# Attention kernel: the prologue's loads in whole rows on two queues, all its rests on VectorE, the deviation read from the bank

## The chip, the cores and the metric

One Trainium2 chip, 8 NeuronCores, one launch. Each core computes one of the eight images and talks to no other. The metric is the device time of the slowest core in microseconds (us). Engines: TensorE (PE), VectorE (DVE), ScalarE (ACT), GpSimd (POOL), and SyncE (SP), which here only issues transfers.

## The reference

Two attention layers over x, 8 images of 512 channels by 32 x 32 pixels, float32, 8 heads of 64. Only the first layer has a group norm ahead of it, and its prologue is what the change touches.

```python
xn  = group_norm(x, 32 groups, eps 1e-6) * gn_w + gn_b          # layer 0 only
qkv = einsum('oc,bct->bot', qkv_w, xn) + qkv_b
w   = softmax(einsum('bct,bcs->bts', q * scale, k * scale), -1)  # scale = 64 ** -0.25 each
h   = einsum('bts,bcs->bct', w, v)
x1  = (x + proj_w @ h + proj_b) / sqrt(2)
# layer 1: the same attention with weights of its own, no norm, no division:
out = x1 + w_proj @ attention(x1) + b_proj
```

## The kernel before, in words

A core holds its image as `acc`: 128 partitions x 4 chunks of channels (`KC`) x 1024 pixels, float32, 2 MB. Projections run on TensorE in a format of fewer mantissa bits (fp32r). To keep precision each operand is split into a rounded part `HI` and a rest `LO` (value minus rounded part), and a product is three matmuls: HI x HI, HI x LO, LO x HI. x's parts are in `xs[:, HI or LO, chunk, pixels]`, those of the weights in `w_q`, `w_k`, `w_v`, `w_o`. A "half" is 512 of the 1024 pixels.

The prologue, in the order of the work:
- SyncE issues x as 8 half-row transfers (256 KB each) in the order of the chunks, then four weight tiles (`FIRST_W`: w_k, w_q, and two of w_v, 256 KB each, put into the idle buffer `probs_t0`), then four small tables (`bias`, `gnw`, `gnb`, `obias`; all count on the semaphore `params`), then two more weight stages.
- GpSimd builds constants. VectorE takes the statistics of each half row in the order of the chunks (L616 to L618, two instructions for a chunk once both its halves have landed), merges them (L624), and TensorE averages over the groups with a small matmul (L397). VectorE copies the group mean out of the bank (L635), subtracts it from the channel means (L639), squares, adds the channel variance; a second small matmul (L403) gives the group variance; VectorE adds eps (L654), GpSimd raises to -0.5 (L771), and VectorE forms the coefficients `coef_a` (L661) and `coef_b` (L663, L665), then scales two bias tables (L700, L701).
- ScalarE rounds the four first weights (L511). GpSimd makes their rests (L760): w_k and w_q right behind its -0.5 power, w_v's two after its rests of x.
- For each half of x VectorE writes the four rounded chunks (`split_first`, L669); ScalarE writes the normalised x unrounded into the idle buffer `probs_blocks0` under the name `raw` (L507); the rests, raw minus rounded, are made by GpSimd for chunks 0 and 1 (L755) and by VectorE for chunks 2 and 3 (L680).
- TensorE waits for these with `x_hi` and `x_split` and runs three groups of 12 matmuls (L312): k half 0, q half 0, k half 1. In a k group all eight matmuls on rounded x come first, the four on rests last, chunks in the order 0, 2, 1, 3. ScalarE moves each group out of its bank (L462). Then the first scores (L344), which need all three, start the main loop.

Every engine has its instruction order written out by hand; each waits only on semaphores. The main loop over 32 steps a layer (scores, maximum, exponential, scaling, transposition, attention, projections) is the same before and after, and so is the boundary between the layers, where GpSimd still makes half of the rests of x.

The lines between the landing of x and the second small matmul:

```python
for c in range(KC):
    dve.wait_ge(acc_ready[c], 32)
    channel_stats(2 * c)
    channel_stats(2 * c + 1)
channel_moments()
group_mean()
deviation()
```

Of the kernel before, what the change touches and what calls it, by code (L numbers as in the profile page):

```python
# [11 lines left out]
P = 128  # L12
# [71 lines left out]
def build(nc, x, w, b, gn, pb, y):  # L84
# [9 lines left out]
    with ExitStack() as ctx:  # L94
# [60 lines left out]
        stage_used = [sem(f"stage_used{i}") for i in range(2)]  # L155
        w_hi = sem("w_hi")
        w_ready = {n: sem(f"w_ready_{n}") for n in "qkvo"}
        acc_ready = [sem(f"acc_ready{c}") for c in range(KC)]
# [84 lines left out]
        def _(sp):  # L243

            for c in range(KC):
                for half in range(2):
                    sp.dma_start(acc[:, c, halves[half]], x[c * P:(c + 1) * P, halves[half]]).then_inc(acc_ready[c], 16)
            for n, (kind, pair) in enumerate(FIRST_W):
                sp.dma_start(first_w(n).rearrange("p k m -> p (k m)"), w[pair, :, KINDS.index(kind), :]).then_inc(w_first[n], 16)
            sp.dma_start(bias[:], b.rearrange("t p j -> p t j")).then_inc(params, 16)  # L250
            sp.dma_start(gnw[:], gn[0]).then_inc(params, 16)
            sp.dma_start(gnb[:], gn[1]).then_inc(params, 16)
            sp.dma_start(obias[:], pb.rearrange("l p c -> p l c")).then_inc(params, 16)
            for n in range(2):
# [183 lines left out]
        def _(act):  # L438
# [69 lines left out]

            def round_w(kind, pair, source):

                nc.scalar.activation(w_tile(kind, pair, HI), source, ACT.Copy).then_inc(w_hi, 1)  # L511

            def next_stage(n):

                act.wait_ge(stage_used[n % 2], 1).then_inc(stage_used[n % 2], -1)
                load_stage(act, n + 2)

            for n, (kind, pair) in enumerate(FIRST_W):

                act.wait_ge(w_first[n], 16)  # L520
                round_w(kind, pair, first_w(n))

# [6 lines left out]
            for layer in range(LAYERS):  # L529
                before = BETWEEN  # L530
                for step in range(STEPS):
# [10 lines left out]
                    for n, kind, pair, at in passes(layer):  # L542
                        if at == step:

                            act.wait_ge(stage_ready[n % 2], 16).then_inc(stage_ready[n % 2], -16)
                            round_w(kind, pair, stage[n % 2][:])
                    before = steps[layer][step]
# [14 lines left out]
        def _(dve):  # L562
# [67 lines left out]

            def group_mean():

                dve.wait_ge(to_dve, 1).then_inc(to_dve, -1)
                n = bank[0, ("norm", "mean")]
                own(nc.vector.tensor_copy(gmean[:], ps_m[n][:, 0:2 * KC].rearrange("p (c s) -> p c s", s=2)[:, :, 0]))  # L635
                dve.sem_inc(small_free[n], 1)

            def deviation():
                nc.vector.tensor_tensor(cvar[:], moments[:, :, 0], gmean[:], ALU.subtract).then_inc(dve_own, 1)  # L639

# [17 lines left out]
            def coefficients():  # L658

                dve.wait_ge(rstd_ready, 1)  # L660
                nc.vector.tensor_tensor(coef_a[:], rstd[:], gnw[:], ALU.mult).then_inc(dve_own, 1)  # L661
                last_step()
                nc.vector.tensor_tensor(coef_b[:], gmean[:], coef_a[:], ALU.mult).then_inc(dve_own, 1)  # L663
                last_step()
                nc.vector.tensor_tensor(coef_b[:], gnb[:], coef_b[:], ALU.subtract).then_inc(coef_ready, 1)  # L665

# [10 lines left out]
            def rest_x(layer, half, c, source):  # L677

                dve.wait_ge(x_hi, hi_count(layer, half, c))
                nc.vector.tensor_tensor(xs[:, LO, c, halves[half]], source[:, c, halves[half]], xs[:, HI, c, halves[half]].bitcast(F32), ALU.subtract).then_inc(x_split[half][1], 1)  # L680

# [4 lines left out]
            for c in range(KC):  # L686

                dve.wait_ge(acc_ready[c], 32)
                channel_stats(2 * c)
                channel_stats(2 * c + 1)  # L690
            channel_moments()
            group_mean()
            deviation()
            deviation_squared()
            channel_variance()
            group_variance()

            dve.wait_ge(params, 64)
            coefficients()
            own(nc.vector.tensor_scalar(bias[:, :, 0], bias[:, :, 0], SCALE, None, ALU.mult))  # L700
            own(nc.vector.tensor_scalar(obias[:, 0, :], obias[:, 0, :], oscale[:, 0:1], None, ALU.mult))  # L701
            for half in range(2):
                for c in range(KC):
                    split_first(half, c)
                for c in range(KC // 2, KC):

                    dve.wait_ge(x_ready[1], 1).then_inc(x_ready[1], -1)
                    rest_x(0, half, c, raw)
            for layer in range(LAYERS):
                before = []  # L710
# [30 lines left out]
        def _(pool):  # L741
# [41 lines left out]
            inverse_root()  # L783
            for n, (kind, pair) in enumerate(FIRST_W[:2]):
                rest_w(kind, pair, first_w(n))
            for half in range(2):
                for c in range(KC // 2):

                    pool.wait_ge(x_ready[0], 1).then_inc(x_ready[0], -1)
                    rest_x(0, half, c, raw)  # L790
            for n, (kind, pair) in enumerate(FIRST_W[2:]):
# [63 lines left out]
```

## Time and profile before

| | |
|---|---|
| median of 3 runs | 495.32 us (494.28 to 495.69) |
| the profiled execution | 495.4 us |
| its span, slowest core (7) | 493.7 us |
| spans of the cores | 487.8 to 493.7 us |
| busy, share of the span | PE 91%, DVE 75%, PEld 59%, ACT 51%, POOL 45% |
| first matmul of a projection starts | 21.99 us |
| first scores start | 35.09 us |

The span runs from the first to the last instruction of a core; the device time has 1.7 us more. Busy shares are averages over stages with different limits. "DVEq", "POOLq", "PEq" and "issue" as releasers mean that the engine waited in its own instruction stream for a semaphore. Where the start of an instruction plus its duration passes the next one's start, the two overlap in the engine's pipeline. PE and PEld are TensorE's matmuls and its weight loads.

### The profile page before, as it was taken

The page shows a single profiled execution, that of the slowest core. Times are in us where ns is not written, and L with a number is a line of the kernel's source. Part 1 is how long each engine was busy: PE and PEld are TensorE (multiplying, and loading weights), DVE is VectorE, ACT ScalarE, POOL GpSimd, SP SyncE. Part 2 cuts the span into 40 slices and gives each one's busy share as a digit, 9 for nine tenths or more (in the row PEclk, how much of TensorE's full clock was granted, in tenths as well). Part 3 has the DMA queues.
Part 4 walks back from the last instruction along what each step waited for, and adds up shares of the span by engine and source line. Part 5 has one row for each costly group of instructions (what it writes and reads, how often), then busy time and mean ns, then how long its engine had stood idle before and what let it go on. Part 6 is the DMA issues. An engine that isn't in the chain of part 4 may idle for free. (4 is left out here: it accounts for less than half of the span.)

```text
span 493.7 us, 8504 instructions; the slowest of 8 cores (487.8 to 493.7 us)
## 1 busy us (share of the span) xinstructions
PE 450.3 (91%) x2756; PEld 293.5 (59%) x2756; DVE 372.1 (75%) x496; ACT 252.4 (51%) x437; POOL 220.9 (45%) x211
## 2 busy tenths in 40 slices
PE   0389999999999999988999999999999999988995
PEld 0257767666565565544876766666656566544584
DVE  4675776888888885888765577688888888788842
ACT  1535565555545554544543556555544555354464
POOL 1542454545544552654332445554554554345321
PEclk9999999999999999988999999999999999998899
DMA  8400588997978897888700058779787777477763
GB/s 187 112 1 1 118 192 169 207 211 167 206 176 186 168 212 160 198 182 196 161 2 1 22 145 202 178 177 224 186 201 172 171 185 176 115 176 168 177 172 106
DMA packets 32171, 76.08 MB, mean 154 GB/s; under 512 B 10112, under 2 KB 11136, under 8 KB 32128
## 3 DMA queue, kind: packets, MB, share of 16 engines
q1 hardware_dynamic: 28384, 68.73, 59.1%
q10 hardware_dynamic: 3744, 6.82, 7.6%
q8 instruction: 22, 0.36, 0.3%
q14 instruction: 21, 0.17, 0.1%
HBM read 10.51 MB, written 2.10 MB: 26 GB/s over the span
## 5 line engine op out<-in xcount | busy, mean ns | idle before, releaser
L750 POOL TENSOR_SCALAR probs<-probs,row_inv 128x1024 f32<-128x1024 f32 x120 | 134.7, 1123 | 210.0 <-POOLq L749 108.8
L571 DVE TENSOR_REDUCE neg_max<-ps_scores 128x1 f32<-128x1024 f32 x128 | 155.2, 1213 | 85.1 <-DVEq L570 84.6
L454 ACT ACTIVATE probs<-ps_scores,neg_max 128x1024 f32<-128x1024 f32 x120 | 134.3, 1119 | 137.6 <-ACTq L450 137.1
L587 DVE STREAM_TRANSPOSE probs_blocks<-probs 128x1024 f32<-128x1024 f32 x120 | 146.8, 1223 | 0.0
L344 PE MATMUL ps_scores<-k_heads,q_heads 64*128 64x512 f32 x512 | 132.0, 635 | 14.4 <-ACT probs L454 7.4
L375 PE MATMUL ps_small<-probs_t,v_pixels 128*64 128x256 f32 x1024 | 117.4, 383 | 0.8 <-PEq L284 0.8
L375 PEld LDWEIGHTS ps_small<-probs_t,v_pixels 128*64 128x64 f32 x1024 | 72.8, 137 | 36.1 <-issue 1.6
L344 PEld LDWEIGHTS ps_scores<-k_heads,q_heads 64*128 64x128 f32 x512 | 45.2, 189 | 66.1 <-issue 47.3
L390 PEld LDWEIGHTS ps_small<-o_hi,w_o 128*128 128x128 f32 x256 | 44.6, 193 | 41.9 <-issue 41.9
L390 PE MATMUL ps_small<-o_hi,w_o 128*128 128x256 f32 x256 | 62.9, 310 | 1.2 <-PEq L284 1.1
L312 PE MATMUL ps_small<-xs,w_k 128*128 128x512 f32 x192 | 50.0, 409 | 7.1 <-DVE xs L669 6.0
L597 DVE TENSOR_TENSOR acc<-ps_small,acc 128x512 f32<-128x512 f32 x64 | 42.4, 663 | 12.9 <-DVEq L595 12.7
L326 PEld LDWEIGHTS ps_small<-w_v,xs 128*128 128x128 f32 x384 | 47.0, 191 | 6.2 <-issue 6.1
L326 PE MATMUL ps_small<-w_v,xs 128*128 128x256 f32 x384 | 49.0, 285 | 0.0
L312 PEld LDWEIGHTS ps_small<-xs,w_k 128*128 128x128 f32 x192 | 36.2, 195 | 19.0 <-DVE xs L669 7.4
L312 PE MATMUL ps_small<-xs,w_q 128*128 128x512 f32 x192 | 46.8, 393 | 0.0
L312 PEld LDWEIGHTS ps_small<-xs,w_q 128*128 128x128 f32 x192 | 35.3, 188 | 10.0 <-issue 3.0
L390 PE MATMUL ps_small<-o_lo,w_o 128*128 128x256 f32 x128 | 36.6, 286 | 0.0
L766 POOL TENSOR_TENSOR o_lo<-o_sum,o_hi 128x256 fp32r<-128x256 f32 x32 | 24.0, 749 | 15.2 <-POOLq L765 15.2
L390 PEld LDWEIGHTS ps_small<-o_lo,w_o 128*128 128x128 f32 x128 | 24.9, 195 | 0.0
L454 ACT ACTIVATION_READ_ACCUMULATOR probs<-ps_scores,neg_max 128x1 f32 x120 | 23.3, 194 | 0.0
L576 DVE RECIPROCAL row_inv<-row_sum 128x1 f32<-128x1 f32 x128 | 19.0, 148 | 3.0 <-ACT probs_blocks L454 2.6
(64 smaller groups left out, 236.7 us busy)
## 6 DMA issues: line engine op xcount, KB each, us to landing
probs_t<-probs_blocks SPq DMA_DIRECT2D x480, 128.0 KB, 3.0
w_stage<-w ACTq DMA_DIRECT2D x26, 256.0 KB, 5.0
acc<-x SPq DMA_DIRECT2D x8, 256.0 KB, 6.1
probs_t<-w SPq DMA_DIRECT2D x4, 256.0 KB, 9.0
y<-acc SPq DMA_DIRECT2D x4, 256.0 KB, 2.1
y<-acc SPq DMA_DIRECT2D x8, 128.0 KB, 1.9
w_stage<-w SPq DMA_DIRECT2D x2, 256.0 KB, 5.6
bias<-b SPq DMA_DIRECT2D x1, 12.0 KB, 8.5
```

Source lines behind the costliest of these rows:

```text
L312: last = nc.tensor.matmul(out[:], wt[kind][:, wl, k, :], xs[:, xl, k, halves[half]], start=n == 0, stop=n == len(terms) - 1)
L326: last = nc.tensor.matmul(out[:, i * 256:(i + 1) * 256], xs[:, xl, k, pixels], wv[:, wl, k, :], start=m == 0, stop=m == len(terms) - 1)
L344: last = nc.tensor.matmul(ps_s[(first + h) % SLOTS][:, halves[half]], qs[rows, p % 2, qb * P:(qb + 1) * P], ks[rows, p % 2, halves[half]], ...
L375: last = nc.tensor.matmul(out[h * D:(h + 1) * D, 0:256], vst[:, p, c, h * D:(h + 1) * D], pt[quarter % 2][:, :, c, h, :].rearrange("p a (b ...
L390: last = nc.tensor.matmul(out[:, i * 256:(i + 1) * 256], wo[p % 2][:, wl, 2 * part + i, :], o[:, quarter % 2, :], start=n == 0, stop=n == 2)
L454: nc.scalar.activation(probs_of(layer, u), ps_s[n % SLOTS][:], ACT.Exp, bias=neg_max[:, u % 2:u % 2 + 1], accum_out=row_sum[:, u % 2:u % 2 ...
L571: nc.vector.tensor_reduce(neg_max[:, u % 2:u % 2 + 1], ps_s[(2 * layer * STEPS + u) % SLOTS][:], AX_X, ALU.max, negate=True).then_inc(max_ ...
L576: nc.vector.reciprocal(row_inv[:, u % 8:u % 8 + 1], row_sum[:, u % 2:u % 2 + 1]).then_inc(inv_ready, 1)
L587: done = nc.vector.transpose(blocks[g % 3][:, :, :, u % 2, u // 2 % 2, :].rearrange("p t c i -> p c t i"), probs_of(layer, u).rearrange("p ...
L597: add = nc.vector.tensor_tensor(at, ps_m[n][:].rearrange("p (c q) -> p c q", c=2), at, ALU.add)
L750: nc.gpsimd.tensor_scalar(probs_of(layer, u), probs_of(layer, u), row_inv[:, u % 8:u % 8 + 1], 1.0, ALU.mult, ALU.mult).then_inc(probs_rea ...
L766: nc.gpsimd.tensor_tensor(o_lo[:, quarter % 2, :], o_sum[:, quarter % 2, :], o_hi[:, quarter % 2, :].bitcast(F32), ALU.subtract).then_inc( ...
```

## The change

SyncE issues chunks 0 and 1 of x as whole rows (512 KB each) and the first weights right behind them; ScalarE issues chunks 2 and 3 and the small tables on its own queue, ahead of its first rounding. VectorE waits for one landing a chunk. The deviation is computed from the bank itself, and the copy of the group mean comes after the variance's last instruction. VectorE makes the rests of w_k (ahead of its wait for the group variance) and w_q (behind the four roundings of half 0) and all rests of x; the two bias scalings move behind the roundings of half 0. GpSimd makes none of these rests, waits on `first_split` until VectorE is through with them, and then makes the two of w_v. ScalarE's first two roundings signal `w_first_hi` instead of `w_hi`.

```diff
--- before.py
+++ after.py
@@ -154,6 +154,8 @@
         stage_ready = [sem(f"stage_ready{i}") for i in range(2)]
         stage_used = [sem(f"stage_used{i}") for i in range(2)]
         w_hi = sem("w_hi")
+        w_first_hi = sem("w_first_hi")
+        first_split = sem("first_split")
         w_ready = {n: sem(f"w_ready_{n}") for n in "qkvo"}
         acc_ready = [sem(f"acc_ready{c}") for c in range(KC)]
         acc_done = sem("acc_done")
@@ -242,15 +244,10 @@
         @block.sync
         def _(sp):
 
-            for c in range(KC):
-                for half in range(2):
-                    sp.dma_start(acc[:, c, halves[half]], x[c * P:(c + 1) * P, halves[half]]).then_inc(acc_ready[c], 16)
+            for c in range(KC // 2):
+                sp.dma_start(acc[:, c], x[c * P:(c + 1) * P, :]).then_inc(acc_ready[c], 16)
             for n, (kind, pair) in enumerate(FIRST_W):
                 sp.dma_start(first_w(n).rearrange("p k m -> p (k m)"), w[pair, :, KINDS.index(kind), :]).then_inc(w_first[n], 16)
-            sp.dma_start(bias[:], b.rearrange("t p j -> p t j")).then_inc(params, 16)
-            sp.dma_start(gnw[:], gn[0]).then_inc(params, 16)
-            sp.dma_start(gnb[:], gn[1]).then_inc(params, 16)
-            sp.dma_start(obias[:], pb.rearrange("l p c -> p l c")).then_inc(params, 16)
             for n in range(2):
                 load_stage(sp, n)
 
@@ -506,19 +503,25 @@
 
                 nc.scalar.activation(raw[:, c, halves[half]], acc[:, c, halves[half]], ACT.Identity, bias=coef_b[:, c:c + 1], scale=coef_a[:, c:c + 1]).then_inc(x_ready[late(c)], 1)
 
-            def round_w(kind, pair, source):
-
-                nc.scalar.activation(w_tile(kind, pair, HI), source, ACT.Copy).then_inc(w_hi, 1)
+            def round_w(kind, pair, source, signal):
+
+                nc.scalar.activation(w_tile(kind, pair, HI), source, ACT.Copy).then_inc(signal, 1)
 
             def next_stage(n):
 
                 act.wait_ge(stage_used[n % 2], 1).then_inc(stage_used[n % 2], -1)
                 load_stage(act, n + 2)
 
+            for c in range(KC // 2, KC):
+                act.dma_start(acc[:, c], x[c * P:(c + 1) * P, :]).then_inc(acc_ready[c], 16)
+            act.dma_start(gnw[:], gn[0]).then_inc(params, 16)
+            act.dma_start(gnb[:], gn[1]).then_inc(params, 16)
+            act.dma_start(bias[:], b.rearrange("t p j -> p t j")).then_inc(params, 16)
+            act.dma_start(obias[:], pb.rearrange("l p c -> p l c")).then_inc(params, 16)
             for n, (kind, pair) in enumerate(FIRST_W):
 
                 act.wait_ge(w_first[n], 16)
-                round_w(kind, pair, first_w(n))
+                round_w(kind, pair, first_w(n), w_first_hi if n < 2 else w_hi)
 
             act.wait_ge(coef_ready, 1)
             for half in range(2):
@@ -543,7 +546,7 @@
                         if at == step:
 
                             act.wait_ge(stage_ready[n % 2], 16).then_inc(stage_ready[n % 2], -16)
-                            round_w(kind, pair, stage[n % 2][:])
+                            round_w(kind, pair, stage[n % 2][:], w_hi)
                     before = steps[layer][step]
                 for key in before + END_A:
                     take(layer, key)
@@ -628,15 +631,16 @@
 
                 dve.wait_ge(dve_own, 1).then_inc(dve_own, -1)
 
-            def group_mean():
+            def deviation():
 
                 dve.wait_ge(to_dve, 1).then_inc(to_dve, -1)
+                nc.vector.tensor_tensor(cvar[:], moments[:, :, 0], ps_m[bank[0, ("norm", "mean")]][:, 0:2 * KC].rearrange("p (c s) -> p c s", s=2)[:, :, 0],
+                                        ALU.subtract).then_inc(dve_own, 1)
+
+            def keep_group_mean():
+
                 n = bank[0, ("norm", "mean")]
-                own(nc.vector.tensor_copy(gmean[:], ps_m[n][:, 0:2 * KC].rearrange("p (c s) -> p c s", s=2)[:, :, 0]))
-                dve.sem_inc(small_free[n], 1)
-
-            def deviation():
-                nc.vector.tensor_tensor(cvar[:], moments[:, :, 0], gmean[:], ALU.subtract).then_inc(dve_own, 1)
+                nc.vector.tensor_copy(gmean[:], ps_m[n][:, 0:2 * KC].rearrange("p (c s) -> p c s", s=2)[:, :, 0]).then_inc(small_free[n], 1)
 
             def deviation_squared():
                 last_step()
@@ -662,7 +666,8 @@
                 last_step()
                 nc.vector.tensor_tensor(coef_b[:], gmean[:], coef_a[:], ALU.mult).then_inc(dve_own, 1)
                 last_step()
-                nc.vector.tensor_tensor(coef_b[:], gnb[:], coef_b[:], ALU.subtract).then_inc(coef_ready, 1)
+                own(nc.vector.tensor_tensor(coef_b[:], gnb[:], coef_b[:], ALU.subtract))
+                dve.sem_inc(coef_ready, 1)
 
             def split_first(half, c):
 
@@ -677,7 +682,14 @@
             def rest_x(layer, half, c, source):
 
                 dve.wait_ge(x_hi, hi_count(layer, half, c))
-                nc.vector.tensor_tensor(xs[:, LO, c, halves[half]], source[:, c, halves[half]], xs[:, HI, c, halves[half]].bitcast(F32), ALU.subtract).then_inc(x_split[half][1], 1)
+                part = 1 if layer else late(c)
+                nc.vector.tensor_tensor(xs[:, LO, c, halves[half]], source[:, c, halves[half]], xs[:, HI, c, halves[half]].bitcast(F32), ALU.subtract).then_inc(x_split[half][part], 1)
+
+            def rest_first_w(n):
+
+                kind, pair = FIRST_W[n]
+                dve.wait_ge(w_first_hi, n + 1)
+                nc.vector.tensor_tensor(w_tile(kind, pair, LO), first_w(n), w_tile(kind, pair, HI).bitcast(F32), ALU.subtract).then_inc(w_ready[kind], 1)
 
             nc.vector.memset(oscale[:, 0:1], 2.0 ** -0.5)
             own(nc.vector.memset(oscale[:, 1:2], 1.0))
@@ -685,27 +697,31 @@
                 dve.sem_inc(small_free[n], 1)
             for c in range(KC):
 
-                dve.wait_ge(acc_ready[c], 32)
+                dve.wait_ge(acc_ready[c], 16)
                 channel_stats(2 * c)
                 channel_stats(2 * c + 1)
             channel_moments()
-            group_mean()
             deviation()
             deviation_squared()
             channel_variance()
+            keep_group_mean()
+            rest_first_w(0)
             group_variance()
 
             dve.wait_ge(params, 64)
             coefficients()
-            own(nc.vector.tensor_scalar(bias[:, :, 0], bias[:, :, 0], SCALE, None, ALU.mult))
-            own(nc.vector.tensor_scalar(obias[:, 0, :], obias[:, 0, :], oscale[:, 0:1], None, ALU.mult))
             for half in range(2):
                 for c in range(KC):
                     split_first(half, c)
-                for c in range(KC // 2, KC):
-
-                    dve.wait_ge(x_ready[1], 1).then_inc(x_ready[1], -1)
+                if half == 0:
+                    rest_first_w(1)
+                    own(nc.vector.tensor_scalar(bias[:, :, 0], bias[:, :, 0], SCALE, None, ALU.mult))
+                    own(nc.vector.tensor_scalar(obias[:, 0, :], obias[:, 0, :], oscale[:, 0:1], None, ALU.mult))
+                for c in range(KC):
+
+                    dve.wait_ge(x_ready[late(c)], 1).then_inc(x_ready[late(c)], -1)
                     rest_x(0, half, c, raw)
+            dve.sem_inc(first_split, 1)
             for layer in range(LAYERS):
                 before = []
                 for step in range(STEPS):
@@ -781,13 +797,7 @@
                                     pattern=[[per_group, P // per_group], [0, per_group]], channel_multiplier=-1).then_inc(const_ready, 1)
             own(nc.gpsimd.memset(power[:], -0.5))
             inverse_root()
-            for n, (kind, pair) in enumerate(FIRST_W[:2]):
-                rest_w(kind, pair, first_w(n))
-            for half in range(2):
-                for c in range(KC // 2):
-
-                    pool.wait_ge(x_ready[0], 1).then_inc(x_ready[0], -1)
-                    rest_x(0, half, c, raw)
+            pool.wait_ge(first_split, 1)
             for n, (kind, pair) in enumerate(FIRST_W[2:]):
                 rest_w(kind, pair, first_w(2 + n))
             for layer in range(LAYERS):
```

## Rows read from the trace of the kernel before

**Rows 1.** The page, busy time of each engine, share of the span, instructions

```profile
PE 450.3 (91%) x2756; PEld 293.5 (59%) x2756; DVE 372.1 (75%) x496; ACT 252.4 (51%) x437; POOL 220.9 (45%) x211
```

**Rows 2.** Spans and granted clock of the cores

```profile
core 7: 493.7 us, clock 0.984
```

**Rows 3.** Timeline of PE, core 7: start, duration, instructions, idle time before and releaser

```profile
21.99 3.10 PE L312 MATMUL ps_small<-xs,w_k 128*128 128x512 f32 x6 [5.85 <-DVE xs L669]
25.29 2.52 PE L312 MATMUL ps_small<-xs,w_k 128*128 128x512 f32 x6 [0.20 <-DVE xs L669]
27.65 2.92 PE L312 MATMUL ps_small<-xs,w_q 128*128 128x512 f32 x12
30.41 2.65 PE L312 MATMUL ps_small<-xs,w_k 128*128 128x512 f32 x11
33.75 0.47 PE L312 MATMUL ps_small<-xs,w_k 128*128 128x512 f32 x1 [0.69 <-PEq L308]
35.09 1.99 PE L344 MATMUL ps_scores<-k_heads,q_heads 64*128 64x512 f32 x8 [0.87 <-ACT k_heads L462]
...
39.83 3.03 PE L326 MATMUL ps_small<-w_v,xs 128*128 128x256 f32 x24
```

**Rows 4.** Timeline of DVE, core 7

```profile
4.68 1.29 DVE L618 BATCH_NORM_STATS2 stats<-acc 128x6 f32<-128x512 f32 x2 [3.73 <-DMA acc<-x]
8.45 4.07 DVE L618 BATCH_NORM_STATS2 stats<-acc 128x6 f32<-128x512 f32 x6 [2.48 <-DMA acc<-x]
...
14.10 0.16 DVE L635 COPY gmean<-ps_small 128x4 f32<-128x4 f32 x1 [1.01 <-DVEq L633]
14.50 0.16 DVE L639 TENSOR_TENSOR cvar<-moments,gmean 128x4 f32<-128x4 f32 x1 [0.24 <-DVEq L566]
...
16.29 0.16 DVE L654 TENSOR_SCALAR rstd<-ps_small 128x4 f32<-128x4 f32 x1 [1.01 <-DVEq L652]
18.02 1.14 DVE L661 TENSOR_TENSOR coef_a<-rstd,gnw 128x4 f32<-128x4 f32 x1 [1.57 <-POOL rstd L771]
...
19.61 1.16 DVE L665 TENSOR_TENSOR coef_b<-gnb,coef_b 128x4 f32<-128x4 f32 x1
...
21.39 3.85 DVE L669 TENSOR_SCALAR xs<-acc,coef_a,coef_b 128x512 fp32r<-128x512 f32 x4 [0.15 <-DVEq L566]
```

**Rows 5.** Timeline of POOL, core 7

```profile
17.88 1.26 POOL L760 TENSOR_TENSOR w_k<-probs_t,w_k 128x512 fp32r<-128x512 f32 x1
19.49 1.26 POOL L760 TENSOR_TENSOR w_q<-probs_t,w_q 128x512 fp32r<-128x512 f32 x1 [0.35 <-POOLq L759]
...
29.89 1.48 POOL L760 TENSOR_TENSOR w_v<-probs_t,w_v 128x512 fp32r<-128x512 f32 x1
```

**Rows 6.** Timeline of ACT, core 7

```profile
0.79 1.28 ACT L511 ACT_TABLE_LOAD   x1 [0.79 <-PEq L849]
13.82 0.63 ACT L511 ACTIVATE w_k<-probs_t 128x512 fp32r<-128x512 f32 x1 [11.75 <-DMA probs_t<-w]
...
20.81 5.76 ACT L507 ACTIVATE probs_blocks<-acc,coef_b,coef_a 128x512 f32<-128x512 f32 x8 [4.07 <-DVE coef_b L665]
```

**Rows 7.** Single instructions of DVE in narrow windows of the timeline

```profile
21.85 0.54 DVE L669 TENSOR_SCALAR xs<-acc,coef_a,coef_b 128x512 fp32r<-128x512 f32 x1
...
22.30 1.51 DVE L669 TENSOR_SCALAR xs<-acc,coef_a,coef_b 128x512 fp32r<-128x512 f32 x1
...
25.76 0.68 DVE L680 TENSOR_TENSOR xs<-probs_blocks,xs 128x512 fp32r<-128x512 f32 x1
...
31.83 1.77 DVE L680 TENSOR_TENSOR xs<-probs_blocks,xs 128x512 fp32r<-128x512 f32 x1
```

**Rows 8.** The transfers of x (L247): issue ns min/median/max, starts; landing times

```profile
L247 SPq DMA_DIRECT2D acc<-x x8: 384/429/429, 0.8 to 4.1; - x8
...
DMA to landing us min/median/max: 3.3/6.1/7.1
```

**Rows 9.** Stretches of 0.5 us: engines, granted clock, DMA share, GB/s

```profile
4.50:5.00 0.50, 0.00 (x0) 0.00 (x0) 0.32 (x1) 0.00 (x0) 0.00 (x0) 1.00 0.42 16
...
8.50:9.00 0.50, 0.00 (x0) 0.00 (x0) 0.50 (x1) 0.00 (x0) 0.00 (x0) 1.00 1.02 377
...
11.50:12.00 0.50, 0.00 (x0) 0.00 (x0) 0.50 (x2) 0.00 (x0) 0.00 (x0) 1.00 0.00 0
```

## The prediction

> **What bounds the kernel now.** I read the shares first. TensorE is busy for 91% of the span [rows 1], and in the main loop nothing in this change touches it. So only what happens before the main loop can move, and the question is when TensorE gets its first scores. The time goes by the slowest core, core 7, whose span is 493.7 us at a mean granted clock of 0.984 [rows 2]; the profiled execution took 495.4 us, 0.1 above the median of the runs. All sums below are made on core 7 against 495.4.
>
> Then TensorE in the timeline. Its first projection matmul starts at 21.99, the last one that the scores need ends at 34.22, and the first scores start at 35.09 [rows 3]. Whatever moves 35.09 moves the end by as much, because the rest is a loop in which TensorE is never long idle.
>
> Going backwards through VectorE [rows 4]: the statistics of chunk 0 start at 4.68, then VectorE waits 2.48 us and runs the other six instructions without a break from 8.45 to 12.52. So what sets the end of the statistics is the landing of chunk 1 of x, not of chunk 3. Then a serial chain of tiny instructions: mean copied from the bank at 14.10, deviation at 14.50, variance read at 16.29, the two coefficients at 18.02 and 19.61, the first rounding of x at 21.39.
>
> Three things in this chain are dear. Both coefficient instructions with 4 elements per partition last 1.14 and 1.16 us where their like last 0.16 [rows 4]. They start while GpSimd makes the rests of w_k and w_q (17.88 and 19.49, 1.26 us each) and end with them [rows 5]. The same holds for x: a rounding lasts 0.54 alone and 1.51 beside a GpSimd rest, a rest on VectorE 0.68 alone and 1.77 beside one [rows 7]. And the matmuls of the first group go at 0.42 us each (six in 2.52 from 25.29), the next ones at 0.23 (twelve between 27.65 and 30.41) [rows 3].
>
> **The parts of the change, with the arrival of x left as it is.** Clock times are those of core 7's trace; from the second part on they leave out the 0.40 of the first, which is added at the end.
> - Deviation read from the bank: VectorE goes from 14.10 straight to what started at 14.50. Gain 0.40. The copy of the mean and the rest of w_k come behind the variance, in an idle stretch of 1.01 us [rows 4]: 0.16 + 0.68 = 0.84, cost nothing. Uncovered they would cost 0.84. The rest needs the rounded w_k, which is made at 13.82 to 14.45 [rows 6], against about 14.9 when VectorE asks.
> - GpSimd's two weight rests leave the chain. From 18.02 the coefficients follow each other at 0.32 us (the step from 14.50 to the next of its kind is 0.31): 18.02, 18.34, 18.66, and then the rounding of x, with the wait for VectorE's own last write, at about 19.0 instead of 21.39. The scalings of the two biases (0.7 us, of these 2.4) only move behind the roundings. Gain 2.4.
> - Half 0 of x on VectorE alone: four roundings, 0.46 us from start to start (21.39 to 21.85), to 20.8; rest of w_q 0.61; two bias instructions 0.7; then four rests at 0.61 from 22.1, the last done at 24.6. ScalarE's unrounded copies, eight in 5.76 us [rows 6], start at 19.0 and are ahead (fourth at 21.9). Before, the last of these rests was ready at 26.44 (25.76 plus 0.68 [rows 7]).
> - TensorE: first matmul at 19.6. Eight with the rounded x at 0.42, to 23.0; then the four with rests, the last when chunk 3 arrives at 24.7 to 25.0. So the first group ends at about 25.2 where it ended at 27.65: 2.45 gained. The q group and the second k group take 12 x 0.23 each: 30.7. Before, the last matmul of the second k group waited until 33.75 for a rest that lasted 1.77 beside GpSimd [rows 3, 7]; now half 1's rests are done at 28.9, ahead of need at 29.9. The group ends at 30.9 instead of 34.22. Gain at the scores: 3.3, the 2.4 of the chain included.
> - GpSimd now waits for the last rest (28.9) and then makes the two rests for w_v, 1.26 to 1.48 each with 0.35 between: done at about 32.2. Queued behind them are the scalings of the probabilities, first needed some 5 us after the scores. TensorE wanted w_v at 39.83 [rows 3], 4.74 after the first scores; with the scores at 31.8 that is 36.5. Hidden by about 4 us; cover gone, it would cost the excess over that.
> Sum of these: 0.4 + 3.3 = 3.7 us.
>
> The clock is the uncertain term in it. TensorE's step fell from 0.42 to 0.23 about 5 us after its first projection matmul; 5 us after 19.6 is 24.6, just as the first group ends. Were the low rate to last 2 us longer, about 1 us would be lost (bounds: 0 to 1; I take 0).
>
> **The arrival of x.** Before, all eight half rows stood in one queue, issued 0.8 to 4.1, landing 3.3 to 7.1 us after issue [rows 8]: the last at 11.15. Bytes came at 377 GB/s in good stretches and nearly stopped twice, at 4.5 and at 11.5 [rows 9], with issued transfers waiting; so the supply of data was the limit, not the issues. Now chunk 1 (behind chunk 0 on SyncE) shares the supply with chunks 2 and 3 on ScalarE's queue, and VectorE still takes the chunks as 0, 1, 2, 3, so all of 2 and 3 that comes ahead of 1 is of no use. Six statistics instructions, 4.07 us, follow the landing of chunk 1. Ahead it landed with 1.05 MB moved, at 8.45. If both queues share evenly all the way it lands with 2.1 MB moved, 11.15: 2.7 later. If ScalarE starts only after its table load (1.28 us from 0.79 [rows 6]), chunk 0 comes almost alone and chunk 1 with about 1.45 MB, which is 9.3 by the line between 8.45 and 11.15 (0.85 later), and chunk 3 then competes with the weights, which can hold the last statistics up to 1.8. I take the middle of 9.3 and 11.15, 10.2: 1.7 us later. The lower bound: the first half row landed at 4.1, and at 377 GB/s each further 0.26 MB takes 0.70; with the slow stretches gone all eight are in at 9.0 (chunk 1 0.5 later than 8.45, shared evenly) and 1.45 MB at 7.3 (1.1 earlier).
> The Trainium skill ("DMA: Bandwidth & Descriptors", Issuing engines are not separate DMA queues) speaks against this part: transfers issued by several engines run on the same 16 DMA engines and interleave, and a second issuer saves only issue time. By that rule alone the sum would be 3.7 - 2.7 = 1.0; by the row of the first wait on chunk 1 with nothing else changed it would be 3.7. No trace of before shows two queues at once in this stretch.
> The small parameter loads now come behind chunk 3 instead of behind the weights; they are wanted at 18, and before they came after all x as well. No cost. The first weights have two transfers less ahead of them; no gain, since the rests of w_k are made in VectorE's gap.
>
> **Forecast.** 495.4 - 3.7 + 1.7 = 493.4; with the 0.1 to the median, 493.3.
>
> **Rivals.**
> 1. The supply improves: whole contiguous rows and two queues fill the slow stretches. For it: VectorE stood idle for 2.48 us exactly over the slow stretch at 4.5 to 6 and the rate afterwards shows room. Against it: data was in flight there and just didn't come. Chunk 1 by 7.3 to 9.3: shift -1.1 to +0.9, time 490.5 to 492.5, the likelier half (both queues together) at 492.1. Chance 0.28.
> 2. Full even sharing, or chunk 1's tail caught in the second slow stretch: landing 11.15 to 12.3, shift 2.7 to 3.85, time 494.3 to 495.5, no change that can be measured. For it: with a limited supply nothing in the trace favours SyncE's queue, and ScalarE has nothing else to wait for ahead of its issues. Against it: its first work is the table load. Chance 0.24. By the page's rule above this would be the case.
> 3. Slower: chunk 1 lands after 13.7, so that the shift of over 5.2 outweighs 3.7 by the 1.5 us that count. Place: DMA queues, with small parameter packets and weights in the same rings. It decides from 12.2 on (8.45 + 3.7). The 2.1 MB would need 2.5 us more than before. Chance 0.04.
> 4. The rest of w_k holds the chain: it stands ahead of the variance, so if the rounded w_k came later than about 2.4 us behind the end of the statistics, each us costs one. With x early (rival 1) VectorE asks at 13.8 to 15.4 while w_k was rounded at 14.45: a few tenths. As a loss of over 1 us: chance 0.04, time about 494.5.
> The forecast's own case: 0.40, with 492.5 to 494.3 as its range.
>
> **Range and chances.** 0.3% is 1.5 us, about what a measurement of this kernel can tell from no change; the line to "faster" is at 493.8. Faster: nearly all of rival 1 and three quarters of the forecast's case and a little of the others, 0.64. Same: 0.31. Slower: 0.05. The range goes from 491.0 (rival 1 without its last tenths) to 495.0 (inside rival 2).
>
> **What would show it.** The coefficients at 0.16 us each and 0.3 apart, no rounding of x above 0.6, first rounding 6.1 us (was 8.9) behind the end of the statistics, first scores 18.9 us behind it (was 22.6), the rests of w_v over long before TensorE's w_v matmuls. The arrival: the start of VectorE's third statistics instruction, 8.45 before; 10.2 is forecast, 9.0 or less is rival 1, above 11 rival 2. I am wrong if that start isn't where the shift comes from, if VectorE waits ahead of the rest of w_k, or if TensorE's low rate lasts into the q group.

## The result, and the profile after

The changed kernel takes 493.04 us (median of 8 runs) against 495.5 for the kernel before in the same comparison. The ratio is 0.9947, 95% interval 0.9927 to 0.9967: faster by 0.5%, or 2.6 us, within 1.6 to 3.6. Executions in which one die ran at a visibly lower clock, here one of 549.16 us, are left out of all ratios and of the medians of the experiments; without it this median is 492.94. The profiled execution took 492.83 us.

First the spans, then core 7, so that the rows stand beside those of before, all of which are core 7's.

```profile
core 4: 491.1 us, clock 0.987
...
core 7: 490.6 us, clock 0.989
```

VectorE of core 7, changed kernel (start, duration, instruction, idle time and releaser):

```profile
8.03 1.29 DVE L621 BATCH_NORM_STATS2 stats<-acc 128x6 f32<-128x512 f32 x2 [7.08 <-DMA acc<-x]
11.14 3.66 DVE L621 BATCH_NORM_STATS2 stats<-acc 128x6 f32<-128x512 f32 x6 [1.82 <-DMA acc<-x]
14.94 0.43 DVE L627 BATCH_NORM_AGGREGATE moments<-stats 128x2 f32<-128x12 f32 x4
16.38 0.16 DVE L637 TENSOR_TENSOR cvar<-moments,ps_small 128x4 f32<-128x4 f32 x1 [1.01 <-DVEq L636]
...
17.08 0.15 DVE L643 COPY gmean<-ps_small 128x4 f32<-128x4 f32 x1
17.15 0.68 DVE L692 TENSOR_TENSOR w_k<-probs_t,w_k 128x512 fp32r<-128x512 f32 x1
18.17 0.16 DVE L658 TENSOR_SCALAR rstd<-ps_small 128x4 f32<-128x4 f32 x1 [0.34 <-DVEq L656]
19.90 0.16 DVE L665 TENSOR_TENSOR coef_a<-rstd,gnw 128x4 f32<-128x4 f32 x1 [1.57 <-POOL rstd L787]
...
20.52 0.16 DVE L669 TENSOR_TENSOR coef_b<-gnb,coef_b 128x4 f32<-128x4 f32 x1
20.92 1.92 DVE L674 TENSOR_SCALAR xs<-acc,coef_a,coef_b 128x512 fp32r<-128x512 f32 x4 [0.24 <-DVEq L569]
...
28.40 2.49 DVE L686 TENSOR_TENSOR xs<-probs_blocks,xs 128x512 fp32r<-128x512 f32 x4
```

Against [rows 4] two things are seen. Chunk 1 lands at 11.14 instead of 8.45, so the merging of the statistics starts at 14.94 instead of 12.66. And from there all is shorter: the first rounding comes 5.98 us after the start of the merging where it came 8.73, both coefficient instructions last 0.16, and the four roundings 1.92 instead of 3.85. The copy and the rest of w_k lie in the gap: of the idle 1.01 ahead of L654 in [rows 4], 0.34 are left ahead of L658. In the row of 8.45 in [rows 4] idle stretches under 0.15 us do not show; its last two instructions by themselves, kernel before:

```profile
11.23 1.28 DVE L618 BATCH_NORM_STATS2 stats<-acc 128x6 f32<-128x512 f32 x2
```

The last half row of x landed at 11.20 there, so before the change the end of the statistics followed chunk 3 (11.2 and two instructions), not chunk 1. In the changed kernel it follows chunk 1 (11.14 and six instructions without a break, 3.66).

TensorE and GpSimd of the same core:

```profile
21.52 4.24 PE L309 MATMUL ps_small<-xs,w_k 128*128 128x512 f32 x9 [3.50 <-DVE xs L674]
26.20 1.07 PE L309 MATMUL ps_small<-xs,w_k 128*128 128x512 f32 x3 [0.44 <-PEq L305]
27.12 2.98 PE L309 MATMUL ps_small<-xs,w_q 128*128 128x512 f32 x12
29.93 2.88 PE L309 MATMUL ps_small<-xs,w_k 128*128 128x512 f32 x12
33.67 1.99 PE L341 MATMUL ps_scores<-k_heads,q_heads 64*128 64x512 f32 x8 [0.86 <-ACT k_heads L459]
...
38.44 3.03 PE L323 MATMUL ps_small<-w_v,xs 128*128 128x256 f32 x24
```

```profile
28.72 3.32 POOL L776 TENSOR_TENSOR w_v<-probs_t,w_v 128x512 fp32r<-128x512 f32 x1 [8.93 <-issue]
32.40 1.27 POOL L776 TENSOR_TENSOR w_v<-probs_t,w_v 128x512 fp32r<-128x512 f32 x1 [0.35 <-POOLq L775]
```

The last wait of the second k group, 33.75 in [rows 3], is gone: its 12 matmuls run through. The rests of w_v are ready at 33.67, 4.8 us ahead of use.

ScalarE's own stream, same core, shows where its transfers stand:

```profile
0.79 0.89 ACTq L516 DMA_DIRECT2D acc<-x  x2
...
4.15 5.29 ACTq L520 DMA_DIRECT2D obias<-pb  x1
9.47 1.28 ACT L508 ACT_TABLE_LOAD   x1 [9.47 <-issue]
13.22 0.63 ACT L508 ACTIVATE w_k<-probs_t 128x512 fp32r<-128x512 f32 x1 [2.46 <-DMA probs_t<-w]
```

The table load (of ScalarE's function tables), first on ScalarE in [rows 6], now comes after the transfers. Both queues issued x at 0.8.

All eight cores, from the same views (start of the third statistics instruction, which is chunk 1's landing; start of the merging; start of the first scores; means):

```
                 chunk 1   merging   scores   merging to scores
before             8.55     12.80     35.24        22.44
changed           10.68     14.49     33.31        18.82
```

The gain at the scores is 1.0 to 2.7 by core, 1.9 on the mean: 1.4 on core 7 (35.09 to 33.67), 1.0 on core 4 (35.05 to 34.10).

**Where the rest of the time is.** The cores' spans scatter by 5.9 us before and 4.2 after, and for the most part not because of the prologue. Over the 104 core profiles of the 13 kernels here, the time from the first scores to the core's end is 453.0 + 341 x (1 - mean granted clock), with a scatter of 0.4 us and a correlation of 0.97 (a line fitted to them). Core 7 before: 493.7 - 35.09 = 458.6 at 0.984; core 5 before: 487.8 - 35.22 = 452.6 at 1.000. Core 7 before has four stretches of about 3.4 us at a granted clock of 0.50, the lower of TensorE's two levels (1.2 GHz), from 211.5, 225.2, 443.6 and 457.3; core 5 before has none between 27 and 487 us. So which core is slowest, and by how much, goes mostly with such stretches. The line holds for before, changed and all variants, in which the main loop is the same. For the slowest cores of the two profiles it means: core 7 before is 35.09 + 458.6, core 4 of the changed kernel 34.10 + 457.0. Of the 2.6 us between them 1.0 are the prologue; the other 1.6 lie behind it, and by the line 1.0 of these go with the clock (0.984 and 0.987).

### The profile page after: what moved, and what is told of

Its sections match the earlier page's. It is cut to its first block and busy times, and to the rows that moved or that the text cites. A ratio compares the mean times of both kernels' runs of the same rounds, so it can differ in the third digit from the quotient of the medians.

```text
span 491.1 us, 8495 instructions; the slowest of 8 cores (486.9 to 491.1 us)
## 1 busy us (share of the span) xinstructions
PE 448.8 (91%) x2756; PEld 293.2 (60%) x2756; DVE 367.3 (75%) x502; ACT 251.9 (51%) x437; POOL 214.5 (44%) x205
## 5 line engine op out<-in xcount | busy, mean ns | idle before, releaser
L341 PE MATMUL ps_scores<-k_heads,q_heads 64*128 64x512 f32 x512 | 131.1, 632 | 14.4 <-ACT probs L451 7.4
L309 PEld LDWEIGHTS ps_small<-xs,w_k 128*128 128x128 f32 x192 | 36.5, 196 | 15.5 <-issue 4.8
L309 PEld LDWEIGHTS ps_small<-xs,w_q 128*128 128x128 f32 x192 | 35.5, 189 | 10.1 <-issue 3.0
```

Of the source, the lines that this page charges most:

```text
L309: last = nc.tensor.matmul(out[:], wt[kind][:, wl, k, :], xs[:, xl, k, halves[half]], start=n == 0, stop=n == len(terms) - 1)
L341: last = nc.tensor.matmul(ps_s[(first + h) % SLOTS][:, halves[half]], qs[rows, p % 2, qb * P:(qb + 1) * P], ks[rows, p % 2, halves[half]], ...
```

## The experiments

In the text below, "scores" is the mean over the cores of the start of the first scores, one profile a kernel: 35.24 before, 33.31 changed. The kernel before took 495.8 us in the comparisons of experiments 1 to 4 and 7 and 496.0 in those of 5 and 6, so the ratios compare better than the times. Times without a ratio are those of one execution. All diffs are cut, and stand against the changed kernel.

**1. The moved work alone.** The loads of before, all else as changed.

```diff
-            for c in range(KC // 2):
-                sp.dma_start(acc[:, c], x[c * P:(c + 1) * P, :]).then_inc(acc_ready[c], 16)
+            for c in range(KC):
+                for half in range(2):
+                    sp.dma_start(acc[:, c, halves[half]], x[c * P:(c + 1) * P, halves[half]]).then_inc(acc_ready[c], 16)
...
-            act.dma_start(gnw[:], gn[0]).then_inc(params, 16)
+            sp.dma_start(gnw[:], gn[0]).then_inc(params, 16)
```

> The changed kernel with the loads of before: eight half rows of x, weights and tables on SyncE's queue. Theory (the moved work is worth 3.7 us and the new loads cost about 2 of it, because chunk 1 lands at 10.2 to 11.1 instead of 8.45): VectorE's third statistics instruction back at 8.4 to 8.7, first scores at 31.3 to 31.8 on most cores (before 35.05 to 35.45, changed kernel 32.7 to 34.1), time 491.3 to 491.9 against 495.3 to 495.5. Rival (the loads are neutral for the end, the 2.5 us are all that the moved work gives): first scores at 33 to 34, time 493.

Measured: 491.38, ratio 0.9908 (0.9888 to 0.9928), chunk 1 at 8.2 to 8.9, scores 31.77, that is 3.5 us earlier than before. The theory holds. On all cores the last pair of statistics starts 0.02 or 0.03 us after chunk 3's landing (11.2 to 12.3), as it does in the kernel before (11.2 to 11.6).

**2. The loads alone**, in the kernel before (the reverse of that diff).

> The kernel before with the new loads alone. Theory: the start of the third statistics instruction goes from 8.4-8.7 to 10.2-11.1, the end of the statistics from 12.5 to 14 to 14.7, all behind it as before, first scores at 36.5 to 37.3, time 496.8 to 497.7, slower by 1.5 to 2.2. Rival (loads neutral): 495.5 within 0.3. Second rival (the early weights help as well, as the rests of w_k and w_q on GpSimd could start before the power): they can't, GpSimd's order is fixed, so no gain from it.

Measured: 497.02, ratio 1.0027 (1.0010 to 1.0044), chunk 1 at 10.1 to 11.2, scores 36.94, 1.7 later. The two halves multiply to 0.9935 against 0.9947 for the whole, and add up in the scores to -1.8 against -1.9. VectorE of core 7, kernel with the loads alone:

```profile
10.90 3.66 DVE L619 BATCH_NORM_STATS2 stats<-acc 128x6 f32<-128x512 f32 x6 [1.58 <-DMA acc<-x]
...
20.07 1.14 DVE L662 TENSOR_TENSOR coef_a<-rstd,gnw 128x4 f32<-128x4 f32 x1 [1.57 <-POOL rstd L772]
```

**3. Whole rows, one queue.** As 1 (the tables on SyncE's queue too), but x in four transfers of whole rows.

```diff
-            for c in range(KC // 2):
+            for c in range(KC):
                 sp.dma_start(acc[:, c], x[c * P:(c + 1) * P, :]).then_inc(acc_ready[c], 16)
```

> The changed kernel with x in four whole rows, but all on SyncE's queue in the order of the chunks, tables behind the weights on SyncE as before. Theory (it is the sharing between two queues that makes chunk 1 late, not the whole rows): chunk 0 lands at 4.5 to 5, chunk 1 at 8.4 to 8.8, time as with the loads of before, 491.3 to 491.9. Rival (the larger transfers themselves are late, or are quicker): chunk 1 near 10.5 and 493, or below 8 and under 491.

Measured: 490.41, ratio 0.9885 (0.9859 to 0.9911), scores 31.19: the earliest scores here, 2.1 us ahead of the changed kernel, and 2.5 us less time by the medians (3.1 by the ratios). So it is x in the second queue that makes chunk 1 late, not the size of the transfers; with the tables alone in the second queue (experiment 6) it still lands at 7.0 to 9.0. But the theory's landing was wrong as well: chunk 1 comes at 6.5 to 9.0, not 8.4 to 8.8. Core 7 of this kernel, where each chunk has a wait of its own:

```profile
4.66 1.29 DVE L619 BATCH_NORM_STATS2 stats<-acc 128x6 f32<-128x512 f32 x2 [3.71 <-DMA acc<-x]
6.75 1.29 DVE L619 BATCH_NORM_STATS2 stats<-acc 128x6 f32<-128x512 f32 x2 [0.80 <-DMA acc<-x]
8.33 1.28 DVE L619 BATCH_NORM_STATS2 stats<-acc 128x6 f32<-128x512 f32 x2 [0.29 <-DMA acc<-x]
10.64 1.29 DVE L619 BATCH_NORM_STATS2 stats<-acc 128x6 f32<-128x512 f32 x2 [1.02 <-DMA acc<-x]
```

The mean start of the merging is 12.34, against 12.94 with eight half rows. Whole rows in chunk order are worth 0.6 us there, and 0.6 at the scores. (The same loads in other kernels: 12.80 before, 12.34 in experiment 11, so the 0.6 could be 0.5.) Chunk 1 comes a whole microsecond earlier, but chunk 3 sets the end, as the row of 10.64 shows.

**4. Half rows on two queues.** The changed kernel, first halves on SyncE's queue, second halves on ScalarE's.

```diff
-            for c in range(KC // 2):
-                sp.dma_start(acc[:, c], x[c * P:(c + 1) * P, :]).then_inc(acc_ready[c], 16)
+            for c in range(KC):
+                sp.dma_start(acc[:, c, halves[0]], x[c * P:(c + 1) * P, halves[0]]).then_inc(acc_ready[c], 16)
...
-            for c in range(KC // 2, KC):
-                act.dma_start(acc[:, c], x[c * P:(c + 1) * P, :]).then_inc(acc_ready[c], 16)
+            for c in range(KC):
+                act.dma_start(acc[:, c, halves[1]], x[c * P:(c + 1) * P, halves[1]]).then_inc(acc_ready[c], 16)
```

> The changed kernel with x in half rows, first halves on SyncE's queue and second halves on ScalarE's, both in the order of the chunks. Theory: both queues advance chunk by chunk, so chunk 0 lands at about 5 and chunk 1 at 8.5 as with one queue; weights and small tables come as in the changed kernel; time 491.3 to 492. Rival (two queues fill the slow stretch in which little arrives): chunk 1 by 7.5 and 490.5. Second rival (two queues cost throughput): chunk 1 at 9.5 or later, 492.5.

Measured: 492.75 (0.9939, 0.9917 to 0.9962). Chunk 1 lands at 7.3 to 8.9, as forecast, and yet little is gained: the merging starts 1.4 us earlier than in the changed kernel, the scores only 0.8 (32.50). A new wait took it. On five of eight cores the first coefficient waits for the last small table instead of for GpSimd; on core 6 the idle time ahead of it is 3.19 us, where the power alone takes 1.57:

```profile
19.39 0.16 DVE L665 TENSOR_TENSOR coef_a<-rstd,gnw 128x4 f32<-128x4 f32 x1 [3.19 <-DMA obias<-pb]
```

**5. The same, tables behind the weights on SyncE.**

> Half rows of x on both queues as before, but the small tables behind the weights on SyncE's queue instead of behind x on ScalarE's. Theory (with halves on two queues and the tables on ScalarE's, five of eight cores waited up to 1.7 us longer for the last table at the first coefficient): this wait is gone or shorter, first scores at 31.0 to 32.4 and time 491.3 to 491.9. Rival (the two queues themselves cost it): the wait stays, first scores 32.5 on the mean and 492.7.

Measured: 490.55 (0.9872, 0.9836 to 0.9908), the idle time ahead of the first coefficient 1.57 on all cores, scores 32.07. The wait is gone, but the scores gain 0.4 only and stay 0.3 behind one queue with half rows (experiment 1) and 0.9 behind experiment 3. Chunk 1 comes no later on two queues, but chunk 3 does: its pair of statistics starts at 11.79 on the mean against 11.51 in experiment 1. The total cannot tell this version from experiment 3; the scores can.

**6. Whole rows on one queue, the tables alone on ScalarE's.**

> x in four whole rows on SyncE's queue in the order of the chunks, weights behind them, the four small tables alone on ScalarE's queue from 0.8 us, all else as changed. Theory (the tables are no part of the chain where they land before 16, and their 50 KB in small packets cost x little): chunk 1 at 6.5 to 9 as with the tables on SyncE, first scores at 30.5 to 31.8, time 490.4 within 0.6. Rival (the small packets in the second queue hold x up, as chunks did): chunk 3 lands a microsecond later, 491.4.

Measured: 492.08 (0.9914, 0.9880 to 0.9947), scores 32.65, 1.5 later than in 3. The theory has chunk 1 right (7.0 to 9.0) and the scores and the time wrong; the rival's late chunk 3 came too, by 0.8 us on the mean. Five cores wait for a table that was issued at about 2.2 us. Transfers of core 4, this kernel (KB, us from issue to landing):

```profile
acc<-x SPq DMA_DIRECT2D x4, 512.0 KB, 6.5
...
gnb<-gn ACTq DMA_DIRECT2D x1, 2.0 KB, 6.0
bias<-b ACTq DMA_DIRECT2D x1, 12.0 KB, 15.4
obias<-pb ACTq DMA_DIRECT2D x1, 4.0 KB, 16.5
```

12 KB in runs of 12 bytes take 15.4 us beside x and the weights in the other queue; at the end of SyncE's queue in experiment 3 the same table took 10.2, the last one 5.6 (core 4). The tables are 20 KB in all, not the 50 of the expectation, and bytes are not what they wait for. Packets, MB and share of the two queues (q1 is SyncE's, q10 ScalarE's) on core 4 from 3 to 16 us:

```profile
q1 hardware_dynamic: 1238, 3.23, 87.2%
q10 hardware_dynamic: 1250, 0.02, 5.3%
```

For each packet of x or of the weights one tiny packet of a table went through. On the other three cores x itself was late (merging at 14.3 to 15.5), which the packets don't explain.

**7. The order of the statistics.** The changed kernel, VectorE taking chunks 0, 2, 1, 3.

```diff
-            for c in range(KC):
+            for c in K_ORDER:
                 dve.wait_ge(acc_ready[c], 16)
```

> The changed kernel, VectorE taking the chunks' statistics in the order 0, 2, 1, 3. Theory (both queues share evenly, so chunks 0 and 2 land together near 8 and 1 and 3 together near 11; the order of the statistics wastes what came): the last four statistics start at 10.2 to 11.1 and take 2.5, the statistics end 1.2 us earlier than in the changed kernel, first scores at 31.5 to 32.9 (mean of the cores 33.3 there), time near 491.8. Rival (chunk 3 lands later than chunk 1, behind the weights): the end moves by less than 0.5 and the time stays at 493.

Measured: 491.94 (0.9918, 0.9892 to 0.9944), merging at 13.39 instead of 14.49, scores 32.39 instead of 33.31. Core 2 of this kernel:

```profile
6.79 2.48 DVE L621 BATCH_NORM_STATS2 stats<-acc 128x6 f32<-128x512 f32 x4 [5.84 <-DMA acc<-x]
10.41 2.47 DVE L621 BATCH_NORM_STATS2 stats<-acc 128x6 f32<-128x512 f32 x4 [1.14 <-DMA acc<-x]
```

Two chunks are there, then the other two: the queues share evenly (on core 7 of the changed kernel, 188 packets and 0.70 MB each from 3 to 9 us). Of the 1.1 us gained, 0.2 are given back on the mean, since the tables are the next thing late (waits of 1.85 to 2.58 on three cores).

**8. A head start for SyncE.** ScalarE waits for GpSimd's constants ahead of its transfers (`act.wait_ge(const_ready, 1)`).

> The changed kernel with ScalarE's transfers issued only after GpSimd's constants, at about 2.8 us instead of 0.8, so that SyncE's two chunks have a head start of 2 us. Theory: chunk 0 lands at 4.5 to 5.5, chunk 1 at 8 to 9 instead of 10.2 to 11.1, but chunk 3 then shares with the weights and lands at 11.5 to 13, so that the statistics end at 13 to 14.3. Rival (the low supply, not the sharing, makes chunk 1 late): chunk 1 at 10 or later.

Measured in its profile (494.82 us). Chunk 1 lands much earlier, at 5.7 to 8.0, so the sharing had made it late. But chunk 2, issued at 2.8, lands at 12.5 to 13.8 and chunk 3 at 14.4 to 15.8: later than forecast by about 3 us, and the scores are at 35.45. The delay comes ahead of the first packet of ScalarE's queue: it starts at 6.3 to 7.9 us, 3.5 to 5.1 after the issue, where in the changed kernel it started at 2.2 to 2.7, at most 1.9 after. Once it runs, the queue has nearly half of the packets and more than half of the bytes, as a packet of x is twice one of the weights. Core 1 from 8 to 13 us:

```profile
q10 hardware_dynamic: 246, 0.93, 55.6%
q1 hardware_dynamic: 307, 0.56, 45.5%
```

Why the first packet waits is open.

**9. The rests of w_k and w_q back on GpSimd.**

```diff
-            rest_first_w(0)
...
-                    rest_first_w(1)
...
+            for n, (kind, pair) in enumerate(FIRST_W[:2]):
+                rest_w(kind, pair, first_w(n))
             pool.wait_ge(first_split, 1)
```

> The changed kernel, with the rests of w_k and w_q made by GpSimd again behind its power, all else as changed. Theory (an instruction of VectorE with two inputs in its memory waits for a GpSimd one that runs): the first and third coefficient instructions last 1.1 to 1.2 us again instead of 0.16, the first rounding comes 8.0 to 8.2 us after the end of the statistics instead of 6.1. Rival (the tiny instructions were long for another reason, such as the wait for the power): they stay at 0.16 and 6.1.

Measured in its profile (495.46 us): core 1, VectorE, then GpSimd.

```profile
19.95 1.14 DVE L665 TENSOR_TENSOR coef_a<-rstd,gnw 128x4 f32<-128x4 f32 x1 [1.57 <-POOL rstd L785]
...
21.55 1.16 DVE L669 TENSOR_TENSOR coef_b<-gnb,coef_b 128x4 f32<-128x4 f32 x1
```

```profile
19.82 1.26 POOL L774 TENSOR_TENSOR w_k<-probs_t,w_k 128x512 fp32r<-128x512 f32 x1
21.43 1.26 POOL L774 TENSOR_TENSOR w_q<-probs_t,w_q 128x512 fp32r<-128x512 f32 x1 [0.35 <-POOLq L773]
```

ScalarE's first two roundings signal `w_hi` again, as before. The 1 us are back, twice, and the first rounding is 7.95 us after the start of the merging instead of 5.98. The scores come 1.4 later behind the merging (20.2 against 18.8), not 2.0: VectorE saves the 0.6 of w_q's rest (its first rest of x comes 2.64 us after the first rounding instead of 3.24). The Trainium skill ("SBUF — State Buffer", Who interferes with whom) has this as a rule: VectorE with two inputs in SBUF contends with a GpSimd instruction that reads SBUF, and the later one waits for the other to end. The ends in the two fences, 21.09 and 21.08, and 22.71 and 22.69, agree.

**10. The rests of chunks 0 and 1 back on GpSimd.**

> The changed kernel, with the rests of chunks 0 and 1 of x made by GpSimd again. Theory: the third and fourth rounding of a half last 1.5 instead of 0.54, the four roundings take 3.85 instead of 1.92, the four rests of half 1 end at least 0.5 us later than in the changed kernel in spite of half the rests for VectorE, and first scores come 0 to 0.8 us later after the end of the statistics than its 18.9 to 19.4. Rival (dividing the rests is worth more than the contention costs): first scores earlier than 18.7 after the end of the statistics.

Measured in its profile (492.88 us). Core 0, VectorE:

```profile
21.26 3.92 DVE L674 TENSOR_SCALAR xs<-acc,coef_a,coef_b 128x512 fp32r<-128x512 f32 x4 [0.24 <-DVEq L569]
```

As in [rows 4] the four roundings take twice as long as alone. Scores 20.1 us behind the merging on six cores, 21.2 and 21.4 on two, against 18.8: 1.3 and more lost, beyond the 0 to 0.8 expected. Dividing the rests costs more than doing them all on one engine.

**11. The deviation from the copy again**, in kernel 3.

> The kernel with x whole on one queue, with the mean copied from the bank and the deviation taken from the copy again. Theory: 0.40 us from the copy's start to the deviation's, all behind it 0.40 later: first rounding 6.35 to 6.4 us after the start of the merging of the statistics (5.97 in the changed kernel). Rival (the stretch behind the variance was too short for the copy and the rest of w_k, so that the shift is paid back): 6.0 to 6.2.

Measured in its profile (490.39 us), core 4:

```profile
13.49 0.16 DVE L635 COPY gmean<-ps_small 128x4 f32<-128x4 f32 x1 [1.01 <-DVEq L634]
13.89 0.16 DVE L637 TENSOR_TENSOR cvar<-moments,gmean 128x4 f32<-128x4 f32 x1 [0.24 <-DVEq L567]
```

0.40 from start to start, the first rounding 6.38 after the merging instead of 5.98, scores 31.59 instead of 31.19. The total can't resolve 0.4 us in one run; the rows can.

## Where the prediction held and where it missed, point by point

- *The moved work is worth 3.7 us.* 18.82 instead of 22.44 from the merging to the scores: 3.6. Its terms: deviation 0.40 (measured 0.40), coefficients and bias scalings 2.4 (8.73 to 5.98 with the 0.40: 2.35), first group 5.6 us from its first matmul to the next group (21.52 to 27.12: 5.6). On core 4 that stretch was 6.1, as the low matmul rate went on; the bound of 0 to 1 us for it was used there by half.
- *Chunk 1 lands at 10.2, 1.7 us later.* The shift came out at 1.7 on the mean of the cores, and by luck: both of its steps were off. Chunk 1 landed at 10.68 on the mean, 2.1 later, and on core 7, for which the sum was made, at 11.14, 2.7 later, which is rival 2's figure. That was made up in part by the reading of [rows 4] that VectorE ran "without a break from 8.45 to 12.52" and that chunk 1, not chunk 3, set the end of the statistics. It was not so: the last pair waited for chunk 3 (11.23 after a landing at 11.20), and without waits the six last 3.66, not the 4.07 that the prediction carried over. 2.1 - 0.4 = 1.7, the merging's shift. On core 7 it is 2.7 - 0.4 = 2.3, and the scores came 1.4 earlier there, where 2.0 was forecast.
- *ScalarE starts after its table load.* It did not: its transfers went out at 0.79 and the table load at 9.47, behind them. The case that fits is rival 2's even sharing, with chunks 0 and 2 together and 1 and 3 together (experiment 7). Its landing time, 11.15 to 12.3, was met by core 7 alone (11.14); the others had 10.2 to 11.1.
- *The supply of data is the limit* (rival 1: it improves). Only a little: on core 7 the stretches of [rows 9] at 4.5 and 11.5 are filled (311 and 116 GB/s), but 5.5 to 6.0 is empty instead (25 GB/s), and from 1.5 to 11.2 the mean is 243 GB/s against 238. Whole rows in one queue were quicker by 0.6 (experiment 3), a term that the sum did not have.
- *The tables cost nothing.* True of the changed kernel by a narrow margin: seven cores did not wait, core 2 for 0.14 us. The last of them lands 17.8 us into the span on core 4 and 19.6 on core 2. "They came after all x as well" was no argument: what counts is how long a table in small runs takes in a queue that shares (experiments 4, 6 and 7).
- *GpSimd waits for the last rest and takes 1.26 to 1.48 for each.* Neither: `first_split` is raised in VectorE's stream behind its last rest, without a wait for that rest's end, and GpSimd started at 28.72, beside VectorE's last four rests. Its first rest took 3.32 and ended at 32.04, 1.15 after the last of these (30.89). The end was still near: 32.2 less 0.4, plus the 2.3 by which the merging moved on this core, is 34.1, measured 33.67, hidden by 4.8.
- *Rest of w_k in the gap, no wait for w_k* (rival 4), and no slowdown (rival 3): right. w_k was rounded at 13.22 to 13.85 on core 7, asked for at 17.15.
- The total: 495.5 - 2.5 = 493.0 against 493.3 forecast. The scores moved by 1.9, the time by 2.5 with an interval of 1.6 to 3.6; the difference is inside it. So the time agrees to 0.3 us with a sum made on core 7, where the scores gained 0.6 less than forecast; that closeness is chance, as is which core is slowest.

## What to carry to other kernels

When work is waited for in an order, put its loads into one queue in that order: here one queue with the same whole rows (and the tables behind them) had its scores 2.1 us ahead of the version on two. Before saying which landing ends a stretch of work, read the instructions one by one: a merged row hides short waits. Before pricing a shared chain, look for tiny instructions that last as long as a neighbour engine's big one; each of them is an edit that costs nothing. And a small table is not a small load: count its packets, list the landing time of each table, and ask how far it is from being the next thing late.

## What the runs showed of the hardware that I had not expected

- With x at 0.8 on both queues a 512 KB chunk landed 7.2 to 10.2 us after issue on core 7, with one queue 3.8 to 8.5. While both queues have work they take turns by packets, whatever the size of these: on core 7 of the changed kernel 188 and 188 from 3 to 9 us (0.70 MB each), and 494 and 497 from 11.5 to 16, when ScalarE's are those of the tables (0.90 MB against 0.01). That is how 4 KB of tables issued at 2.2 us could land 16.5 us later (experiment 6). The Trainium skill ("DMA: Bandwidth & Descriptors", Queues, rings and completion order) says that each DMA engine turns between the queues by packets, not by transfers; these counts and the even landing of whole chunks fit.
- A queue that got its first transfer 2 us after the other, 2.8 against 0.8, moved nothing for 3.5 to 5.1 us (experiment 8), and its chunks landed 10.2 to 12.3 us after issue (core 1). Why, and what the slow stretches of [rows 9] are, was not found.
- A GpSimd rest that lasts 1.27 alone took 3.31 or 3.32 beside VectorE's back-to-back rests, on all eight cores: the loser of the contention may wait through several instructions, not one.
- Time after the prologue is close to a straight line in the mean granted clock, 3.4 us for each hundredth, over all kernels here.
